# A recommendation tower on one core: pair rows read from the first copy in HBM, the last pair's layers tile by tile, tables on two queues, lookups in other places

## What was changed

- The second copy in HBM is gone. The rows of the pairs are read from the first copy by four DMA per tile instead of one; the semaphore of the reads is one per tile of a pair.
- The third and fourth transposes swap places with the second lookup of A and of B (the last pair keeps the old place for B).
- Tables are issued by SyncE (4, 6, 0, 2) and ScalarE (5, 7, 1, 3) instead of all by SyncE.
- In the last pair, the layers of the pair before are finished ahead of the last gram instead of behind it; the last pair's own layers run for one tile of 128 samples, then for the other, with PSUM outputs of 128 columns.

```diff
-    USES = (("T", 0, 0), ("A", 0), ("T", 0, 1), ("T", 0, 2), ("A", 1), ("T", 0, 3), ("T", 0, 4),
-            ("T", 1, 0), ("B", 0), ("T", 1, 1), ("T", 1, 2), ("B", 1), ("T", 1, 3), ("T", 1, 4))
+    USES = (("T", 0, 0), ("A", 0), ("T", 0, 1), ("T", 0, 2), ("T", 0, 3), ("A", 1), ("T", 0, 4),
+            ("T", 1, 0), ("B", 0), ("T", 1, 1), ("T", 1, 2), ("T", 1, 3), ("B", 1), ("T", 1, 4))
+    LAST_USES = USES[:11] + (("B", 1), ("T", 1, 3), ("T", 1, 4))
...
             def rearrange_gram(i, b):
...
                 for j in range(LANES):
-                    sp.dma_start(lanes[j], gout[N * j:N * (j + 1), j]).then_inc(s_scr1, 16)
-                reach(s_scr1, 64 * (t + 1))
-                sp.dma_start(rows[0:full].rearrange("(n e) s -> n e s", e=SKEW),
-                             cells[0:F * (N + 1)].rearrange("(n e) s -> n e s", e=N + 1)
-                             [:, 1:SKEW + 1]).then_inc(s_scr2, 16)
-                sp.dma_start(rows[full:PAIR_ROWS], cells[SKEW + 1:SKEW * (N + 1):N + 1]).then_inc(s_scr2, 16)
-                reach(s_scr2, 32 * (t + 1))
-                sp.dma_start(z_raw[:, :, b * P:(b + 1) * P],
-                             scr2[b].rearrange("(c p s) -> p c s", c=ZC, p=ZP)).then_inc(s_zld, 16)
+                    sp.dma_start(lanes[j], gout[N * j:N * (j + 1), j]).then_inc(s_scr, 16)
+                reach(s_scr, 64 * (t + 1))
+                for c in range(ZC):
+                    n0, n1 = rows * c, min(rows * (c + 1), F)
+                    sp.dma_start(z_raw[0:SKEW * (n1 - n0), c, cols],
+                                 cells[n0 * (N + 1):n1 * (N + 1)].rearrange("(n e) s -> n e s", e=N + 1)
+                                 [:, 1:SKEW + 1]).then_inc(s_zld[b], 16)
+                sp.dma_start(z_raw[ZP - SKEW:ZP, ZC - 1, cols],
+                             cells[SKEW + 1:SKEW * (N + 1):N + 1]).then_inc(s_zld[b], 16)
...
-            for x in range(NA, NL):
-                load_table(x)
+            load_table(sp, 4)
+            load_table(sp, 6)
             load_idx(0, 1)
             load_dense(0, 1)
-            for x in range(NA):
-                load_table(x)
+            load_table(sp, 0)
+            load_table(sp, 2)
...
# ScalarE
+            for x in (5, 7, 1, 3):
+                load_table(act, x)
...
             all_pairs(act, pair)
-            relu2(PAIRS - 2)
-            take_y(PAIRS - 2)
-            split_pairs(PAIRS - 1)
-            for h in range(2):
-                relu1(PAIRS - 1, h)
-            relu2(PAIRS - 1)
-            take_y(PAIRS - 1)
+            last_relu1(0)
+            split_pairs(PAIRS - 1, 1)
+            last_relu2(0)
+            last_y(0)
+            last_relu1(1)
+            last_relu2(1)
+            last_y(1)
...
# TensorE, in a pair
+                transposes(0, 3, i)
                 lookups(("A", 1), i)
-                transposes(0, 3, i)
                 transposes(0, 4, i)
...
+                if final(i):
+                    lookups(("B", 1), i)
                     layer1(i - 1, 2)
-                transposes(1, 4, i)
-                if from_pair(i, 1):
                     layer1(i - 1, 3)
+                    transposes(1, 3, i)
+                    layer2(i - 1, 0)
+                    layer2(i - 1, 1)
+                    transposes(1, 4, i)
+                    layer3(i - 1)
+                else:
+                    transposes(1, 3, i)
+                    lookups(("B", 1), i)
+                    if from_pair(i, 1):
+                        layer1(i - 1, 2)
+                    transposes(1, 4, i)
+                    if from_pair(i, 1):
+                        layer1(i - 1, 3)
                 gram(i, 1)
 
             all_pairs(pe, pair)
-            for c2 in range(HC2):
-                layer2(PAIRS - 2, c2)
-            layer3(PAIRS - 2)
-            for c in range(HC1):
-                layer1(PAIRS - 1, c)
-            pe.wait_ge(s_y, PAIRS - 1)
-            pe.wait_ge(s_gram_v, 2 * TILES)
-            for c in range(HC1):
-                if c % (HC1 // 2) == 0:
-                    pe.wait_ge(s_h1, 2 * (PAIRS - 1) + c // (HC1 // 2) + 1)
+            for b in range(2):
+                if b:
+                    pe.wait_ge(s_gram_v, 2 * TILES)
+                    pe.wait_ge(s_gram_a, 2 * TILES)
+                for c in range(HC1):
+                    layer1(PAIRS - 1, c, b)
+                if not b:
+                    pe.wait_ge(s_gram_v, 2 * TILES)
+                    pe.wait_ge(s_gram_a, 2 * TILES)
                 for c2 in range(HC2):
-                    layer2(PAIRS - 1, c2, (c,))
-            layer3(PAIRS - 1)
+                    layer2(PAIRS - 1, c2, b)
+                pe.wait_ge(s_y, PAIRS - 1 + b)
+                layer3(PAIRS - 1, b)
```

More of the change, by code:

```diff
@@ L29, in weight_rows, with dlrm_tower_kernel @@
     return rows
-def dlrm_tower_kernel(nc, dense, ids, tables, W1p, W1d, b1, W2, b2, W3, scr1, scr2, y):
+def dlrm_tower_kernel(nc, dense, ids, tables, W1p, W1d, b1, W2, b2, W3, scr, y):
     fp32, fp32r, fp16, i32 = mybir.dt.float32, mybir.dt.float32r, mybir.dt.float16, mybir.dt.int32
@@ L87, in dlrm_tower_kernel, with last_pair @@
     assert PRO % 2 == 0 and STEADY % 2 == 0
+    def last_pair(i):
+        return isinstance(i, int) and i == PAIRS - 1
     def place(use, i):
-        p = USES.index(use)
+        if isinstance(i, int) and i < 0:
+            return use[1], use[1]
+        p = (LAST_USES if last_pair(i) else USES).index(use)
         return p % 2, PRO + STEADY * i + p
@@ L155, in dlrm_tower_kernel @@
         s_gathered, s_open, s_step = sem("s_gathered"), sem("s_open"), sem("s_step")
-        s_scr1, s_scr2, s_zld, s_out = sem("s_scr1"), sem("s_scr2"), sem("s_zld"), sem("s_out")
+        s_scr, s_out = sem("s_scr"), sem("s_out")
+        s_zld = [sem(f"s_zld{b}") for b in range(2)]
         s_ident0, s_ident, s_ident16, s_row0, s_row, s_ids16, s_wsum = (
@@ L167, in dlrm_tower_kernel @@
         s_zd_h, s_zd_l, s_zp_h, s_zp_l = sem("s_zd_h"), sem("s_zd_l"), sem("s_zp_h"), sem("s_zp_l")
+        s_last1, s_last_h1, s_last2, s_last_h2, s_last3 = (
+            sem(n) for n in ("s_last1", "s_last_h1", "s_last2", "s_last_h2", "s_last3"))
         s_h1, s_h2, s_y = sem("s_h1"), sem("s_h2"), sem("s_y")
@@ L258, in by_sample, with out1, out2, columns @@
             return x.rearrange("p (b g j) -> p b j g", b=2, j=LANES)
[L260 to L267, removed]
+        def out1(i, c, b=None):
+            if b is not None:
+                bank = ps_g[:, 0, c // 2] if b else ps_t[:, c // 2]
+                return bank[:, c % 2 * P:(c % 2 + 1) * P]
+            return ps_m[:, c % 2 * 2 * P:(c % 2 + 1) * 2 * P]
+        def out2(i, c, b=None):
+            if b is not None:
+                return ps_g[:, 1, b, c * P:(c + 1) * P]
             return ps_m[:, c * 2 * P:(c + 1) * 2 * P]
+        def columns(b):
+            return slice(0, 2 * P) if b is None else slice(b * P, (b + 1) * P)
+        def load_table(eng, x):
+            eng.dma_start(raw[x], tables[LOOK[x] - 1].rearrange("(p c) d -> p (c d)", c=LC[x])).then_inc(s_table[x], 16)
         @block.sync
@@ L295, in rearrange_gram @@
                 reach(s_gram_a, 2 * t + 2)
-                lanes = scr1[b].rearrange("(n m j g) -> j n m g", n=N, m=N, j=LANES)
+                if not static(i) or i:
+                    reach(s_zld[b], 64 * i)
+                lanes = scr[b].rearrange("(n m j g) -> j n m g", n=N, m=N, j=LANES)
                 for j in range(LANES):
-                    sp.dma_start(lanes[j], gout[N * j:N * (j + 1), j]).then_inc(s_scr1, 16)
-                reach(s_scr1, 64 * (t + 1))
-                cells = scr1[b].rearrange("(c s) -> c s", s=P)
-                rows = scr2[b].rearrange("(k s) -> k s", s=P)
-                full = F * SKEW
-                sp.dma_start(rows[0:full].rearrange("(n e) s -> n e s", e=SKEW),
-                             cells[0:F * (N + 1)].rearrange("(n e) s -> n e s", e=N + 1)
-                             [:, 1:SKEW + 1]).then_inc(s_scr2, 16)
-                sp.dma_start(rows[full:PAIR_ROWS], cells[SKEW + 1:SKEW * (N + 1):N + 1]).then_inc(s_scr2, 16)
-                reach(s_scr2, 32 * (t + 1))
+                    sp.dma_start(lanes[j], gout[N * j:N * (j + 1), j]).then_inc(s_scr, 16)
+                reach(s_scr, 64 * (t + 1))
                 if not static(i) or i:
@@ L310, in rearrange_gram @@
                     reach(s_zp_l, i)
-                sp.dma_start(z_raw[:, :, b * P:(b + 1) * P],
-                             scr2[b].rearrange("(c p s) -> p c s", c=ZC, p=ZP)).then_inc(s_zld, 16)
+                cells = scr[b].rearrange("(c s) -> c s", s=P)
+                cols = slice(b * P, (b + 1) * P)
+                rows = ZP // SKEW
+                for c in range(ZC):
[5 more added lines that the diff above has]
+                             cells[SKEW + 1:SKEW * (N + 1):N + 1]).then_inc(s_zld[b], 16)
             load_idx(0, 0)
@@ L347, in _ @@
             rearrange_gram(PAIRS - 1, 1)
```

(174 more changed lines are left out.)

2 lines of the change are left out of this document (removed).

## The program it belongs to

```python
e = jnp.stack([tbl_f[ids[:, f]] for f in range(26)], axis=1)          # 2048 x 26 x 128
combined = jnp.concatenate([dense[:, None, :], e], axis=1)            # 2048 x 27 x 128
inter = jnp.einsum('bnd,bmd->bnm', combined, combined)
z = jnp.concatenate([dense, inter[:, TRIU_I, TRIU_J]], axis=1)        # 128 + 351
h = jnp.concatenate([z, dense], axis=1)
h = jnp.maximum(h @ W_top1 + b_top1, 0.0)                             # 607 x 512
h = jnp.maximum(h @ W_top2 + b_top2, 0.0)                             # 512 x 256
y = h @ W_top3                                                        # 256 x 1
```

## The kernel as it stood

| | |
|---|---|
| time, median of 3 executions | 431.15 us (430.15 to 431.8) |
| the profiled execution: its own time | 430.96 us |
| its span in the profile | 429.1 us |
| TensorE matmul / weight load busy | 374.2 us (87%) / 361.4 us (84%) |
| GpSimd, VectorE, ScalarE busy | 286.4 us (67%), 212.6 us (50%), 193.8 us (45%) |
| indirect gathers (L369) | 288, mean 991 ns, idle before them 93.7 us, of it 85.9 us "issue" |
| DMA busy tenths, slices 1 to 6 of 40 (10.7 us each) | 4, 4, 4, 8, 5, 1 |
| GB/s in the same slices | 122, 166, 163, 219, 148, 33 |
| granted clock in the last two slices | 0.5, 0.9 |
| chain that ended last, by engine | PE 78%, DMA 8%, ACT 7%, SyncE's queue 5% |

### Its profile

One profiled execution on the slowest core, in us unless ns is written; L12 is line 12 of the kernel. 1 busy time (PEld: TensorE's weight loads), 2 busy tenths in 40 slices (PEclk: granted clock), 3 DMA queues, 4 the chain that ended last, 5 costly groups with the idle time before them and its releaser, 6 DMA issues.

```text
span 429.1 us, 8378 instructions
## 1 busy us (share of the span) xinstructions
PE 374.2 (87%) x3156; PEld 361.4 (84%) x3156; DVE 212.6 (50%) x214; ACT 193.8 (45%) x283; POOL 286.4 (67%) x296
## 2 busy tenths in 40 slices
PE   0786588888999999999998999899999999999646
PEld 0685478787998899889997999799988998899546
DVE  2559248665655565546555473737464655341000
ACT  2222436443654455544545455454544654454202
POOL 6788748777777777777777778777777777730000
PEclk9999689999999999999999999999999999999959
DMA  4448514343434343334334342525242424230210
GB/s 122 166 163 219 148 33 84 86 99 89 102 78 97 86 86 97 78 96 88 92 73 107 72 107 51 117 60 120 54 107 73 106 68 99 79 75 28 36 35 1
DMA packets 71284, 38.36 MB, mean 89 GB/s; under 512 B 56357, under 2 KB 64869, under 8 KB 71266
## 3 DMA queue, kind: packets, MB, share of 16 engines
q1 hardware_dynamic: 62050, 19.21, 19.6%
q0 software_dynamic: 9216, 18.89, 17.3%
HBM read 32.10 MB, written 8.86 MB: 95 GB/s over the span
## 4 chain that ended last, share of the span: by engine, by line
PE 78%; DMA 8%; ACT 7%; SPq 5%; issue 2%; ACTq 0%
PE ps_t L629 29%; PE ps_g L661 23%; PE ps_m L690 9%; PE ps_t L649 6%; DMA gout<-in_tbl_dram 6%; PE ps_m L700 5%; ACT featT L499 4%; SPq L285 3%; ACT featT L491 2%; PE ps_t L690 2%; PE ps_id L612 2%; PE ps_m L709 1%; SPq L277 1%; DMA gram_lanes_dram<-gout 1%; DMA z_raw<-gram_pairs_dram 1%
## 5 line engine op out<-in xcount | busy, mean ns | idle before, releaser
L369 POOL DMA_INDIRECT emb<-in_tbl_dram,idx x288 | 285.5, 991 | 93.7 <-issue 85.9
L402 DVE TENSOR_TENSOR onehot<-ps_id,row 125x1024 fp32r<-125x1024 f32 (+3 forms) x136 | 153.2, 1186 | 58.3 <-PE ps_id L612 58.3
L629 PE MATMUL ps_t<-onehot,tab_h 125*128 125x256 f32 (+1 forms) x562 | 148.3, 300 | 12.5 <-DVE tab_l L413 8.7
L629 PE MATMUL ps_t<-onehot,tab_l 125*128 125x256 f32 (+1 forms) x562 | 142.4, 290 | 0.0
L629 PEld LDWEIGHTS ps_t<-onehot,tab_h 125*128 125x128 f32 x562 | 112.6, 200 | 14.5 <-issue 12.5
L629 PEld LDWEIGHTS ps_t<-onehot,tab_l 125*128 125x128 f32 x562 | 112.8, 201 | 0.2
L661 PE MATMUL ps_g<-featT 128*108 128x108 f32 x1024 | 101.7, 261 | 3.7 <-ACT featT L491 3.7
L661 PEld LDWEIGHTS ps_g<-featT 128*108 128x108 f32 x1024 | 100.8, 177 | 4.8 <-ACT featT L491 4.4
L491 ACT COPY featT<-ps_t 128x512 f32<-128x512 f32 (+1 forms) x96 | 90.5, 1030 | 1.7 <-PE ps_t L649 1.3
L499 ACT COPY featT<-ps_t 128x256 f32<-128x256 f32 x64 | 38.3, 710 | 103.7 <-PE ps_t L629 103.7
L420 DVE COPY gout<-ps_g 108x864 f32<-108x864 f32 x32 | 33.9, 1058 | 92.9 <-PE ps_g L661 92.9
(11 more groups left out here) (43 smaller groups left out, 155.9 us busy)
## 6 DMA issues: line engine op xcount, KB each, us to landing
gram_lanes_dram<-gout SPq DMA_DIRECT2D x64, 91.1 KB
emb<-in_tbl_dram,idx POOLq DMA_INDIRECT x288, 2.6
z_raw<-gram_pairs_dram SPq DMA_DIRECT2D x16, 175.5 KB
gram_pairs_dram<-gram_lanes_dram SPq DMA_DIRECT2D x16, 169.0 KB
gout<-in_tbl_dram SPq DMA_DIRECT2D x3, 500.0 KB
emb<-in_r_dense_features_dram SPq DMA_DIRECT2D x16, 64.0 KB, 2.0
featT<-in_tbl_dram SPq DMA_DIRECT2D x2, 500.0 KB
early<-in_tbl_dram SPq DMA_DIRECT2D x2, 500.0 KB
```

The lines of the kernel that those rows point to most:

```text
L369: pool.indirect_dma_start(emb[:, b, k, x, :], None, tables[n - 1][:, :], bass.IndirectOffsetOnAxis(ap=idx[:, b, n - 1:n], axis=0),).then_i ...
L402: nc.vector.tensor_tensor(onehot[:, buffer(x, e), 0:c, 0:w].bitcast(fp32r), numbers, mine, ALU.is_equal).then_inc(s_onehot, 1)
L629: last = nc.tensor.matmul(out, part[:, FIRST[x] + e * c + k, :].bitcast(fp32r), onehot[:, buffer(x, e), k, 0:width(x, i)].bitcast(fp32r), ...
```

## Expected

TensorE was taken to bound almost everywhere, waiting for tables before 45 us and alternating with DMA in the last 30 us. Sum: 431 - 8 (start) - 6 (steady part) + 1 (gathers), end cancelling = 418 us, 80% between 412 and 425.

## Measured

Run time went up by 0.8%.

| | before | after |
|---|---|---|
| time, median | 431.32 us (4 runs, 430.15 to 431.8) | 434.53 us (4 runs, 434.27 to 435.01) |
| ratio to before | | 1.008, 95% interval 1.0057 to 1.0103 |
| span of the profiled execution | 429.1 us | 432.5 us |
| first gram (pair 1, tile 1) done | 66.33 us | 66.28 us |
| first gram of the last pair done | 377.19 us | 373.08 us |

The change made the kernel slower by 3.2 us. Each row of the table gives a stage its share of the 3.4 us between the spans: the start 0, the steady part -4.1, from the last pair's first gram to its last +6.4 (22.44 to 28.80 us), from there to the landed reads -1.4 (12.68 to 11.30 us), the rest +2.5 (16.79 to 19.32 us).

A forecast was written before the change was run, and what follows sets the result against it.

The forecast's parts named there:

- My own way to the other side: Whole kernel: start gains nothing, GpSimd holds pairs at 46 us, moved layers lengthen the end 4 us: 435 us; slower 0.03.
- Start: Until the last tables land at 45.28 us: issuing tables on two queues takes 8 us off.
- a second queue should fill that room: First 30 us, DMA engines busy four or five tenths: a second queue uses the rest; part of the 8 us.
- Steady part: 250 us of pairs: one of two 0.8 us waits a pair, the fourth transpose's, loses its cause; eight pairs give 6 us.
- The limit that I saw in GpSimd's gathers: Steady part: 195 gathers of 1.28 us make 46 us a pair; GpSimd's lead shrinks, taking back 1 us.
- End: Last pair and tail: gains from reads and narrower layers against moved layers and ScalarE's split, net nothing.
- these cancel: End: savings in copy, layers 1 to 3 equal the costs of moved layers and ScalarE's split.
- Layers of the pair before ahead of the last gram: End: these layers now stand ahead of the last gram, costing 4.5 us plus a wait.
- One copy in HBM less: End: second copy goes, 3.3 us with its issue; three more reads, at most 0.8 us each, give back about 2.5.
- Layer 1 of the last tile: End: 128 columns cost 110 ns a matmul, as narrow lookups do, so 5.3 us instead of 7.86.
- Layer 2, its ReLU and layer 3: End: these halve with 128 columns, 3 us less.
- ScalarE's split ahead of the first tile's ReLU: End: ScalarE splits the last tile before it frees the first tile's second ReLU, costing 1 us.

## Review

### Why the prediction was wrong

I forecast 418 us and faster; the kernel took 434.53 us against 431.32. The main cause: the new handling of the last pair costs 7.6 us, more than the 4 us that the rest of the change gains. With the last pair's handling put back alone the kernel took 426.95 us, 0.9908 of the time before (interval 0.9883 to 0.9933). Neither half of the new handling pays by itself: with only layers 2 and 3 of the pair before moved ahead of the last gram the kernel took 432.11 us, 5.2 us more than 426.95; with only the last pair run tile by tile it took 439.16 us, 12.2 us more. Together they cost 7.6 us. How that divides depends on the order in which the two are added: 5.2 and 2.4, or 12.2 and -4.6.

My own way to the other side ended at 435 us, near the measured time: ScalarE blocks and the start gains nothing, the gathers take the transposes' gain, the end loses 4 us. It was not the way taken. The start gained nothing, but ScalarE had issued its tables by 2.9 us; the transposes' gain was not lost; and the end lost 7.5 us. That the number fits is luck.

**Start, predicted -8 us, measured 0.** The failed step is "a second queue should fill that room". DMA engines busy four or five tenths were not room that a queue could use: from 20 to 30 us the tables came at 161 GB/s with one queue and at 164 with two. Two queues only shared it, so the first table was ready at 18.6 us instead of 9.8 and the last at 43 instead of 45 us, and the first gram ended at 66.28 instead of 66.33 us. It even began later, at 59.95 us instead of 58.39; it ended at the same time because it ran at full clock (6.33 us) and the one before in part at half (7.94 us). Issuing all tables from one queue again gave 433.47 us against 434.53, so the second queue gains nothing and may cost up to 1 us. The Trainium skill ("DMA: Bandwidth & Descriptors", section "Issuing engines are not separate DMA queues") says that transfers started by several engines share the same DMA engines and that only issue time is saved; the rates here agree.

**Steady part, predicted -6 us, measured -4.1.** The mechanism was right and the size was off. From 66 to 355 us TensorE's waits for ScalarE's lookup copies fell from 14 times 0.8 us (11.5) to 7 (5.8). The first pairs gave part back: the copies that no longer held up the transposes held up the gram (3.4 us instead of 2.5) and other transposes and lookups (1.4 instead of 0.7). The limit that I saw in GpSimd's gathers, 1 us, never acted: TensorE waited for none. A pair took 44.4 us before and 43.8 after, a little less than the gathers' 46, and GpSimd's lead lasted to the end.

**End, predicted 0, measured +7.5 in the trace (+6.4 - 1.4 + 2.5).** The failed step is "these cancel". The 1.4 us that the reads gained are in this sum; they are not in the 7.6 us above, for the run with the old handling keeps them. The single terms:

- Layers of the pair before ahead of the last gram, predicted 4.5 us "plus a wait": 6.4 us in the trace (3.73 and 1.05 us of matmuls, the rest mostly bare waits for two ReLU), 5.2 us by the run. Behind the last gram they had cost nothing, for TensorE waits there for HBM: in the kernel before it stood idle from 405.4 to 413.4 us.
- One copy in HBM less, predicted 0.8 us: 1.4 us. Right in kind.
- Layer 1 of the last tile, predicted 5.3 us instead of 7.86: 10.34 us. This is the worst term. I took 110 ns a matmul from lookups at full clock (36 in 3.97 us), and at full clock the price holds: the first tile's same 48 matmuls took 5.3 us. What failed is the clock. The profile of the kernel before held the warning: 7.86 us for 48 is 164 ns each, above the 120 ns that the same shape took in the steady part, because more than half of it ran at half clock. After the change all of it did, at 215 ns each.
- Layer 2, its ReLU and layer 3, predicted 3 us less: layer 2 took 3.06 us instead of 3.47, for it ran mostly at half clock (the first tile's took 2.27 us at full), and the ReLU and layer 3 took 0.9 us less together: 1.3 us in all.
- ScalarE's split ahead of the first tile's ReLU, predicted 1 us: 0.94 us, by which layer 1 starts later than with both tiles together. The first tile's ReLU (0.66 us) and layer 3 (0.94 us) stand between the split and it.

**What tile by tile really does.** A layer-1 matmul of 128 columns takes 111 ns at full clock and 215 at half, one of 256 columns 120 and 215. So two tiles apart cost nearly twice the TensorE time of two tiles together. Ahead of the last reads the first tile's half is free only as long as it fits in the wait. With layers 2 and 3 of the pair before there too, it did not, for most of it ran at half clock (13.5 us): the kernel took 439.16 us, and TensorE never waited for the reads. And the clock: behind the 5.2 us in which TensorE waits for the last reads, the last tile's layer 1 ran wholly at half clock at 128 columns (10.34 us). With this tile's layers computed at 256 columns the clock was back 4.7 us after their start: 8.00 us for twice the arithmetic, 432.97 us for the kernel. With the wait filled by 40 transposes the clock still fell, 2.8 us into the 128-column layer; eight of ten such runs took 432.2 to 432.7 us and two 429.05 and 429.98 us. The mean clock of these two, 0.994 and 0.996, leaves room for some 5 and 3 us at half clock (my estimate from a span of 427 to 428 us and a clock that is either full or half). Even so the new end loses 2 us or more against the 426.95 us of the old one.

What stays open: what lets the clock fall. In the changed kernel the first tile's 48 matmuls of 128 columns, right behind the last gram, kept the full clock, so 128 columns alone do not make it fall. Each of the three 128-column layers in whose middle it fell had 0.9 to 1.3 us of idle time shortly ahead, a wait for a ReLU; no run closed these short waits. The comparisons show that the clock falls and does not come back there, not why. Each half of the new end depends on the other: tile by tile costs 12.2 us with the seventh pair's layers behind the last gram and 2.4 us with them ahead. Some 3.7 us of the 12.2 lie ahead of the last gram, which in that run waited for ScalarE's splits and ran partly at half clock; the clock's part of the remainder was not measured by itself.

### What to carry to other kernels

Before moving work off the tail, ask what that tail waits for: matmuls that stood in the shadow of a DMA were free, and 4.8 us of them moved ahead of its trigger cost 5.2 us. Splitting a layer in two halves pays only if the price of a matmul falls with its columns; here 128 and 256 columns cost nearly the same, so two halves take nearly twice the time. And price a tail from rows at the clock that it will have: 48 matmuls of 256 columns took 5.7 us at full clock and 7.4 to 8.7 us behind a gap; 48 of 128 columns took 5.3 us at full clock and 10.3 us behind one.

### What the runs showed of the hardware that was not expected

- The granted clock fell to half in the middle of 128-column layer-1 matmuls: 2.8 us after they began in the run with the gap filled, and 0.2 and 2.3 us after they began for the two tiles of the run with the seventh pair's layers behind the last gram (at 406.1 and 423.2 us). TensorE was shown busy within the layer; 0.9 to 1.3 us of idle time stood shortly ahead of it. The Trainium skill ("TensorE: Matmul & The Clock Gate", section "What's actually happening") says that the throttled state is the default and that activity releases it; in the change TensorE was shown busy at half clock for 13 us, from 415.4 to 428.2 us, before the clock was released.
- Once at half, it stayed there to the end of a 128-column layer 1 in all four cases. It came back in layer 2 in the change (428.2 us) and behind the first tile's layer 2 in the run with the seventh pair's layers behind the last gram (419.7 us); in the other two it did not come back before the end. In a 256-column layer 1 of the last pair it came back in all four kernels that had one, 3.1 to 6.2 us after its start.
- Spacing of layer-1 matmuls hardly depends on the columns: 111 against 120 ns. The Trainium skill ("TensorE: Matmul & The Clock Gate", section "Back-to-back issue gap") says that in a stream of weight loads and matmuls both set the spacing, with about 81 ns at 128 columns and 131 at 512. The direction agrees; for these fp32r operands the 128-column figure is 111 ns here, and the measurement decides.
- With the tables on two queues the DMA rate stayed at 164 GB/s, yet once the tables were through, the weights moved at 334 GB/s (45 to 50 us). The DMA engines were not at their limit while the tables loaded (share 0.46 against 1.01); what held the tables at that rate was not tried. One difference stands in the kernel: a table lands on 125 partitions, most of the weights on 128.
